# A two-layer transformer kernel: the first gated MLP's four token chunks one behind the other, half a chunk apart, in place of two pairs in step

### What is the reference?

```python
x = x + 0.5 * _L0_ffn_ref(_layernorm(x), ...)      # experts
x = x + _L0_attn_ref(_layernorm(x), ...)           # state space
x = x + 0.5 * _L0_ffn_ref(_layernorm(x), ...)      # experts
x = x + 0.5 * _L1_ffn_ref(_layernorm(x), ...)      # first MLP
x = x + _L1_attn_ref(_layernorm(x), ...)           # causal attention, 16 heads of 8
x = x + 0.5 * _L1_ffn_ref(_layernorm(x), ...)      # second MLP

def _L1_ffn_ref(x, ...):                           # D_IN 128, D_HID 512
    h = silu(_tlin(x, w1_w, w1_s)) * _tlin(x, w2_w, w2_s)
    h = gelu(_tlin(h, h1_w, h1_s), approximate=False)
    h = gelu(_tlin(h, h2_w, h2_s), approximate=False)
    return _tlin(h, w3_w, w3_s)
```

### What does the change do?

The function that asks for the first MLP's steps is replaced. Chunk 0's gated blocks come first. Then, for each chunk, its eight hidden blocks are asked for one by one; between the third and the sixth of them stand the gated blocks of the chunk behind it, and after the second stand the product down and the transpose out of the chunk ahead of it. The norm and transpose of a chunk are asked for before the hidden blocks of the chunk ahead of it. The steps of `begin` are asked for two at a time beside hidden blocks from chunk 1 on, and beside `down` and `out` from chunk 1's on. The second MLP still uses `mlps`. No instruction's shape changes.

```diff
+    def staggered(steps, beside):
+        def part(c, n, side):
+            for _ in range(n):
+                plan.run(next(steps[c]))
+                if side:
+                    next(beside, None)
+                    next(beside, None)
+
+        part(0, HB, False)
+        for c in range(NC):
+            if 2 <= c + 1 < NC:
+                part(c + 1, MLP_IN, False)
+            for n in range(2 * HB):
+                part(c, 1, c > 0)
+                if n == 1 and c:
+                    part(c - 1, 2, c > 1)
+                if c + 1 < NC and HB // 2 <= n < 3 * HB // 2:
+                    part(c + 1, 1, False)
+        part(NC - 1, 2, True)
+        for _ in beside:
+            pass
+
@@
     for c in (0, 1):
         plan.run(next(mlp[c]))
-    mlps(mlp, begin(), 2)
+    staggered(mlp, begin())
     plan.barrier(1)
```

### What does the profiler show before the change?

One profiled execution on the slowest core, in us unless ns is written; L12 is line 12 of the kernel. 1 busy time (PEld: TensorE's weight loads), 2 busy tenths in 40 slices (PEclk: granted clock), 3 DMA queues, 4 the chain that ended last, 5 costly groups with the idle time before them and its releaser, 6 DMA issues.

```text
span 874.2 us, 14654 instructions
## 1 busy us (share of the span) xinstructions
PE 817.8 (94%) x4862; PEld 420.5 (48%) x4862; DVE 636.8 (73%) x1488; ACT 523.8 (60%) x1082; POOL 202.3 (23%) x276
## 2 busy tenths in 40 slices
PE   5988999898899999999999999999999998889997
PEld 3545765676576454443333343333333322257776
DVE  6785598746747889888979888988888860047563
ACT  4654355576573463666536666654767677758675
POOL 3799468602440130220000000000000000012020
PEclk9999999999899999999969999998999999999999
DMA  6202310100053113010030000000000000000000
GB/s 190 67 10 61 122 49 9 55 2 1 23 148 96 38 47 87 17 41 11 14 69 1 15 9 8 14 2 14 2 1 1 2 1 1 0 2 2 25 3 25
DMA packets 20318, 28.14 MB, mean 32 GB/s; under 512 B 3805, under 2 KB 14557, under 8 KB 19809
## 3 DMA queue, kind: packets, MB, share of 16 engines
q1 hardware_dynamic: 18338, 26.74, 10.4%
q10 hardware_dynamic: 872, 0.16, 0.1%
q0 software_dynamic: 1024, 0.13, 0.1%
HBM read 19.80 MB, written 4.21 MB: 27 GB/s over the span
## 4 chain that ended last, share of the span: by engine, by line
PE 73%; DVE 9%; POOL 8%; issue 3%; ACT 3%; DMA 2%; ACTq 0%; DVEq 0%; POOLq 0%; SPq 0%
PE psum L1740 18%; PE psum L1851 16%; PE psum L1813 14%; PE psum L1834 13%; ACT prob L1222 2%; DVE mpart L1510 2%; PE psum L1797 2%; PE psum L1588 2%; POOL normed L952 1%; PE psum L1836 1%; PE psum L1815 1%; DVE xn L1286 1%; POOL half L940 1%; POOL X L943 1%; POOL rest L932 1%
## 5 line engine op out<-in xcount | busy, mean ns | idle before, releaser
L1222 ACT ACTIVATE prob<-psum 128x512 f32<-128x512 f32 (+3 forms) x640 | 297.0, 537 | 180.7 <-PE psum L1834 94.8
L1510 DVE TENSOR_REDUCE mpart<-psum 128x1 f32<-128x512 f32 (+3 forms) x640 | 351.0, 603 | 53.4 <-PE psum L1813 30.5
L1851 PE MATMUL psum<-prob,vaug 128*9 128x512 f32 (+3 forms) x1280 | 155.1, 538 | 0.2 <-DVE cu L1537 0.2
L1740 PE MATMUL psum<-hidH,fw 128*128 128x512 f32 x288 | 117.2, 407 | 4.3 <-issue 3.8
L1740 PE MATMUL psum<-hidL,fw 128*128 128x512 f32 x288 | 114.1, 396 | 0.0
L1485 DVE TENSOR_TENSOR hidL<-fg,hidH 128x512 fp32r<-128x512 f32 x64 | 44.4, 696 | 60.8 <-ACT hidH L1183 60.8
L1813 PE MATMUL psum<-ks_early,qs_early 72*128 72x512 bf16 (+1 forms) x224 | 78.2, 374 | 4.6 <-DVE mpart L1510 2.1
L1834 PE MATMUL psum<-qs_early,ks_early 74*128 74x512 bf16 (+3 forms) x224 | 75.4, 369 | 3.8 <-DMA qs_early<-mrow 1.5
L1813 PE MATMUL psum<-ks_early,qs_late 72*128 72x512 bf16 (+1 forms) x224 | 76.4, 359 | 0.6 <-DMA qs_late<-part_rows 0.4
L1834 PE MATMUL psum<-qs_late,ks_early 74*128 74x512 bf16 (+3 forms) x224 | 70.1, 359 | 3.3 <-ACT prob L1222 2.4
L1588 PE MATMUL psum<-mw,XT 128*128 128x512 f32 x128 | 66.3, 600 | 0.0
(11 more groups left out here) (189 smaller groups left out, 1279.8 us busy)
## 6 DMA issues: line engine op xcount, KB each, us to landing
fraw<-in_mlp_w SPq DMA_DIRECT2D x11, 256.0 KB, 2.8
fw<-fraw SPq DMA_DIRECT2D x11, 256.0 KB, 2.3
qs_early<-part_rows SPq DMA_DIRECT2D x24, 96.0 KB
ks_early<-part_rows SPq DMA_DIRECT2D x6, 384.0 KB
qs_late<-part_rows SPq DMA_DIRECT2D x24, 96.0 KB
ks_late<-part_rows SPq DMA_DIRECT2D x6, 384.0 KB
rope<-in_rope SPq DMA_DIRECT2D x8, 256.0 KB, 3.7
part_rows<-qparts SPq DMA_DIRECT2D x12, 128.0 KB, 2.9
```

Of the source, the lines that this page charges most:

```text
L1222: e.activation(prob[:, slot, lo:CH], psum[:, b, lo:CH], ACT.Exp, scale=SCALE).then_inc(read[b], 1)
L1510: e.tensor_reduce(mpart[:, s % 2, hh, t, k:k + 1], psum[:, b, 0:n], AX.X, ALU.max).then_inc(read[b], 1)
L1740: m = e.matmul(psum[:, b, :], wt, act, start=i == 0, stop=i == n - 1)
L1851: i = e.matmul(psum[32 * hh:32 * hh + DK + 1, b, lo:CH], vaug[:, k, G * g + hh, :], prob[:, slot, lo:CH], start=k == 0, stop=last, skip_gr ...
```

### How fast was the old version?

| | |
|---|---|
| median of three runs | 879.19 us (878.72 to 879.28) |
| profiled execution | 875.99 us, span 874.2 us |
| granted TensorE clock, mean | 0.982 |
| TensorE (PE) busy | 817.8 us, 94% of the span |
| VectorE (DVE) busy | 636.8 us, 73% |
| ScalarE (ACT) busy | 523.8 us, 60% |
| GpSimd (POOL) busy | 202.3 us, 23% |
| TensorE on the chain that ended last | 73% of the span |

### What did the forecast say?

TensorE was taken to bound the first MLP's hidden layers, VectorE the stretch between (207 to 224 us). Gain: 7.4 us there + 1 clock - 1 borders = 7.4, near 7.5 us, giving 871.7 us, range 866 to 878 us.

### What happened to the run time?

Run time stayed within half a per cent, down by 0.34%.

The change takes 876.07 us in the median of 20 runs, the kernel before 879.18 us in the median of 20 beside it. The ratio is 0.9966, with a 95% interval of 0.995 to 0.9982: faster, by about 3 us. A second set of runs gave 0.9959 (0.9942 to 0.9975).

The account below looks back on a forecast made before the run.

Parts of the forecast that it names:

- The gain of the middle: First MLP, 207 to 224 us: 7.4 of 17 us can go, plus up to 1 us from the lowered clock behind.
- VectorE is half idle: First MLP's hidden layers: staggered gated blocks' VectorE work falls where VectorE is busy only 18.9 of 37 us.
- The step that failed: First MLP's start and end: 1 us lost at layer borders, nothing gained at the end.
- way to the other side: Chunk 3's lone borders stay open 8 to 10 us, maxima used up or awaiting loads: 881.5 us; slower by over 0.2%: 0.10.
- the loss at the end of the kernel before: End of the first MLP before the change: 18.0 - 15.6 = 2.4 us lost by busy time.
- ready sooner: Attention's projections start a chunk earlier, so the first score maxima are ready sooner; no separate size given.
- let the maxima fill such borders: Chunk 3 at the end, without partner: layer borders leave about 2 us each, which first score maxima can fill.

Follow-up runs that it names:

- second trace: The change itself, unedited, run once more and traced again beside the kernel before: 875.61 us, 0.9959 of before.

### Why was the prediction right about the middle and wrong about what comes back?

**The main cause.** The kernel got faster because TensorE no longer stands behind VectorE in the gated blocks of chunks 2 and 3, which before ran both at once, together with the output additions and attention's norms of chunks 0 and 1. Between the second hidden layer of the first chunks and the first score maximum it lost 9.4 us before (counted as the time from start to start of its matmuls, less what they take back to back) and 1.0 us in the change, in both traces of the change. The gain needs both halves of the change: with the staggered order alone, attention's projections asked for from the third chunk on as before, the kernel took 889.4 us (before: 878.6 us beside it), because the keys came so late that most of the first score maxima ran behind the MLP; with the projections alone asked for earlier, from the second chunk on, and the chunks still in pairs, it took 878.6 us, the time of before. Staggered, chunk 0's output leaves 36.5 us behind the first gated matmul in place of 46 us, and the projections that follow it fill the hidden layers.

**The direction and the range held** (876.07 us, in 866 to 878 us); the gain, 3.1 us, was less than half of the 7.5 us forecast.

**The gain of the middle** was forecast at 7.4 us and up to 1 us of clock behind it, and 8.4 us were measured. That the staggered gated blocks would fall where VectorE is half idle was right.

**The step that failed** is the one on what comes back: "I count 1 us lost at borders and nothing gained at the end". By the traces it is 5.5 us without any lowered clock, and 8.9 us in the trace with it, in three places. Two of them are borders that were put too low; the third, the wait for the keys, has no term in the sum, where the earlier projections stand as a help only; that maxima wait for their loads was named only as part of the way to the other side. The prediction also read the loss at the end of the kernel before from busy time, 2.4 us; counted from matmul starts it is 6.1 us (1.9 us in the wait for the keys, 4.2 us behind it), as matmuls that only keep the clock count as busy and busy times overlap.

- The start, 2.3 us more (6.0 in place of 3.7 us). Chunk 0's gated blocks have only two blocks of chunk 1 behind them, and the borders of its two hidden layers have no full partner. With chunks 0 and 1 back in step in front, the start lost 2.7 us, but 5.4 us came back in the middle, in one hole behind chunk 2's gated blocks. The two orders lose about the same in sum by one trace each; the kernel with the front in step took 873.8 us, with an interval that overlaps the change's.
- The wait for the keys, 0.6 to 1.5 us more than before. The planner, which fixes the order by estimated durations, puts the first maximum ahead of a hidden block, and the keys aren't there: 10.1 us pass from the issue of their load to the first maximum (235.59 to 245.65 us; in the six other traces in which the first maximum waits it is 9.8 to 10.9 us). The issue of the load and the first maximum, before and then in the change:

```profile
252.53 1.14 SPq L890 DMA_DIRECT2D ks_early<-part_rows  x3
...
262.34 0.22 PE L1813 MATMUL psum<-ks_early,qs_early 72*128 72x128 bf16 x1 [1.77 <-issue]
```

```profile
235.59 1.14 SPq L912 DMA_DIRECT2D ks_early<-part_rows  x3
...
245.65 0.22 PE L1835 MATMUL psum<-ks_early,qs_early 72*128 72x128 bf16 x1 [2.32 <-issue]
```

That the projections start earlier moved the load of the keys forward by 19 us (from 91.5 to 72.7 us behind the first gated matmul), as the prediction had it ("ready sooner"), but the planner moved the maxima forward as well. In the second trace of the change matmuls at nearly half the pace follow this wait and cost another 2.5 us. With two more hidden blocks ahead of the first maximum, and nothing else edited in the MLP, the kernel took 872.4 us, 0.9924 of before, where the change itself took 0.9966 and 0.9959: some 3 us hang on this wait and the clock behind it. The wait alone cost the kernel before 1.9 us as well.

- The end, 2.6 us more (6.8 in place of 4.2 us). Chunk 3's last borders go through ScalarE and VectorE with nothing of another chunk beside them. The chain of waits of the change shows one (L1762 is a product of the MLP, L1203 Gelu, L1205 the rounded part, L1507 the rest):

```profile
269.87 1.94 PE psum L1762 x8
...
271.89 0.70 ACT fg L1203
...
272.61 0.64 ACT hidH L1205
...
273.27 0.70 DVE hidL L1507
...
274.12 2.13 PE psum L1762 x8
```

From 271.81 to 274.12 us TensorE has no product of the MLP. The prediction let the maxima fill such borders; in the change the last of the 23 ran at 271.63 us, ahead of this border. Asked for only behind chunk 3's output, so that they run where nothing of the MLP is ready, they left the kernel at 875.7 us, as the change: they wait on VectorE between themselves, and what isn't done in the border stands behind the output.

So -8.4 us in the middle and +2.3, +0.6 and +2.6 us make -2.9 us in the first trace (118.65 to 115.80 us). In the second trace the last three are +2.3, +1.5 and +5.1 us, and the sum is +0.5 us (118.65 to 119.25 us). The medians differ by 3.1 us; that the first trace's sum comes out so near is in part luck (see what stays open). The forecast of 871.7 us is near what the kernel takes with the wait for the keys removed, 872.4 us, but that doesn't confirm it, as the forecast had no term for this wait.

**The strongest way to the other side** was that chunk 3's borders stand open for 8 to 10 us and the time ends at 881.5 us. The loss at the end is 6.8 us in all in the trace without a lowered clock, 4.2 us of it there before; it didn't turn the result.

**A rival that the traces exclude** is the loading of tables. Staggered, Tanh of the gated blocks and Gelu of the hidden blocks alternate on ScalarE, so tables might be loaded more often. The table loads at Gelu's line are two in both kernels, 1283 ns each. The Trainium skill, ScalarE: Activation LUTs, What ACT_TABLE_LOAD costs, gives about 1283 ns for one such load; the trace agrees.

**What stays open.** The trace of the kernel before is of an execution of 875.99 us, 3.2 us under the median, and those of the change are of 875.57 and 874.57 us. Up to the first gated matmul the three take 161.0, 162.9 and 161.5 us, and behind the first score 594.5, 595.1 and 591.9 us, though the two of the change have the same instructions. A single trace therefore doesn't place the last 1 to 3 us of either kernel, and how the 3.1 us of the medians divide among the four places is known only as far as these traces go; the ratios of the repeated runs do not depend on that. What repeats is the middle, at about 1 us lost in five traces with this order there.

### What carries over to other kernels?

Staggering two-phase work, so that one chunk's VectorE phase lies beside another's TensorE phase, closed the hole in the middle here and opened one at each end: count the borders of the first and the last chunk, which have no partner, through every engine on the way, before counting the gain. In an order fixed ahead of time, a job that depends on a transfer must stand behind the time that the trace shows from the transfer's issue to the first use that waited for it (9.8 to 10.9 us here); placed 2.5 to 3.4 us too early, it held up work that was ready. And when work is moved, ask what carries the next stage's data: here the order paid only together with the earlier projections.

### What did the runs show of the hardware?

TensorE ran products of 128x512 at two paces, 0.234 us and 0.43 us a step, and a wait of about 3 us was followed by the slower one in some traces and not in others: behind the start's wait of 2.9 us the clock stayed at 1.00 in both traces of the change and fell in those of three other kernels with the same start (0.91, 0.91 and 0.96 granted from 160 to 200 us), and behind the wait for keys it stayed after 2.32 us in one and fell after 3.29 us in the other. In the kernel before it fell at 216.83 us, behind waits of 1.06 and 1.26 us (0.87 granted from 207 to 224 us). The Trainium skill, TensorE: Matmul & The Clock Gate, Wait — 56ns, not 53.3ns?, gives 426.7 and 215.7 ns a step for 512 columns at 1.2 and 2.4 GHz; the slow pace agrees, the fast one is 0.02 us longer here.

A score maximum that waits for its keys held back the matmuls behind it: for 2.32 us the hidden block behind it didn't start, though its inputs were those of the block ahead. With two hidden blocks more put ahead of the maximum, TensorE ran on without a wait. The Trainium skill, Perfetto Trace Analysis, Tensor Engine Instruction (MATMUL, LD_WEIGHTS), says that TensorE's queue reorders only in a limited way, pulling weight loads ahead of matmuls in flight; that the hidden block did not pass the waiting maximum agrees.
